# A graph network's first pass adds gathered rows into a table by rank of target, and its first node phase reads the table instead of fetching rows

## The chip, the cores and the metric

The kernel runs on one core of one Trainium2 chip, in one launch. The core has five engines with queues of their own: PE (matrix products, results in PSUM), DVE (vector work), ACT (pointwise functions and copies), POOL or GpSimd (which issues the indirect transfers here) and SP (which issues plain transfers). They run at the same time and wait for one another by semaphores only. The metric is device time in microseconds; less is better.

## What is computed

Four layers over a graph of 6250 nodes and 106250 edges (sorted by target `dst`), each followed by a residual sum and a layer norm over 128 features. The change concerns the first:

```python
x = _layernorm(x + _L0_gnn_ref(x, edge_index, L0_gnn_weight), axis=-1)
...
msgs = x[src]
agg_sum = jax.ops.segment_sum(msgs, dst, num_segments=n)
agg_mean = agg_sum / jnp.maximum(counts, 1.0)[:, None]
h = jnp.concatenate([x, agg_mean], axis=-1)
return h @ weight
```

The later layers take a maximum over each target's messages (a small network of both ends and an edge weight), a gated convolution, and attention with four heads.

## The kernel before

Edges are padded to 106496, which is 832 tiles of 128 edges, and four tiles make a batch (208 batches). Nodes are 49 tiles of 128, in 13 groups of up to four tiles. Passes over edges and phases over nodes alternate, each closed by a barrier of all engines: `edges_sum`, `nodes(0)`, `edges_max`, `nodes(1)`, and so on.

In the first pass (`edges_sum`) GpSimd's queue is `gatherer`: for each tile one indirect DMA brings 128 rows of `x` by `src` into `gath`, a ring of eight batches (line 521). Before a batch it waits until PE has used the batch eight earlier (`room(gp, s_free, n, depth)`), and from batch 32 on each batch has a further wait, `(s_turn, 11, SET_UP)`, that holds it some 11 tiles behind PE. PE transposes each batch into PSUM (`turn`, line 585); DVE runs a segmented running sum over the 512 edges, which a mask of bytes from memory resets at each new target (`scan`, line 639); PE turns the sums back (`ret`, line 627); ACT copies them to SBUF (line 657) and stores them to a table `run` in memory. SP loads the masks (line 807) and fills another table, `seed`, with zeros (line 397, 52 transfers of 1 MB).

Two other works share that pass. At its start `Setup` loads weights and targets, makes masks on DVE (lines 328 to 346), and PE transposes all of `x` (line 314) with copies by ACT. In its first half `NodeEdges` counts each node's edges: DVE makes two tables of ones and zeros (lines 421 and 423), PE multiplies them (line 436). At the half, `tensor_after` and `vector_after` turn the counts into indices, `has`, and the reciprocal `mean`. In the second half, x W0x is added to `x` three groups at a time (lines 595 and 611).

In the node phase (`nodes_on` with layer 0) GpSimd first fetches each node's last running sum from `run`, 49 indirect transfers (line 1483), and then scatters 49 tiles of a new table into `seed` (line 1569). The other engines take the 13 groups in an order written out in `steps`, with a lag for each piece of work: DVE scales the rows (`prep`, line 1661), PE transposes them and multiplies by W0a (lines 1598 and 1611), DVE adds `x` and takes statistics (lines 1681, 1490, 1493, 1499), ACT normalises (line 1511), PE transposes the new x and makes the next layer's tables (lines 1622 and 1632), ACT copies these (line 1759), SP and GpSimd send them out.

`need`, `room` and `landed` are waits on semaphores; `pipeline` runs its pieces in the order of its list for each batch, each with a lag; `Chain` (`link`) waits for each instruction's own end.

## Time and profile before

| | us |
|---|---|
| median of 3 runs | 5207.69 (5198.79 to 5208.72) |
| the profiled execution's own time | 5200.82 |
| its span, from first to last instruction | 5198.9 |
| gathers of the first pass, first to last start | 5.29 to 1056.05 |
| first gather of the second pass | 1197.05 |

The span is that of the profiled execution alone. Busy shares over the span mix stages with different limits: four passes with 832 gathers or none, and four node phases. So what concerns the change is read from the first 1200 us, by engine and by stage. The mean granted clock of PE over the span is 0.681 of full speed.

### The profile page before, as it was taken

The numbers are of one execution on the slowest core, as the hardware profiler recorded it, in microseconds if no ns is written. First come the engines' busy times: TensorE is split into PE (matmuls) and PEld (weight loads), VectorE is DVE, ScalarE is ACT, GpSimd is POOL, SyncE is SP. The second block draws the span as 40 slices with busy tenths as digits, with TensorE's granted clock in tenths as the row PEclk, the third lists the DMA queues.
The fourth block names the chain that finished last, engine by engine and source line by source line (L and its number), as shares of the span: only waits on it lengthen the run. The fifth ranks groups of instructions, "written<-read, shape, count | busy, mean of one in ns | idle before, by whom it ended". The sixth has DMA issues, their size and how long they took to land. (4 is left out here: it accounts for less than half of the span.)

```text
span 5198.9 us, 82680 instructions
## 1 busy us (share of the span) xinstructions
PE 3451.3 (66%) x19084; PEld 2648.9 (51%) x19084; DVE 3446.6 (66%) x6723; ACT 1663.5 (32%) x3857; POOL 3879.2 (75%) x4265
## 2 busy tenths in 40 slices
PE   4444444356666666664888888877764787888784
PEld 3333333343444444443666666656653566666662
DVE  6555322235888888873777777779886566666665
ACT  1111111133333333342222222248873122222225
POOL 7777777767777777767777777769877777777773
PEclk7555555568888888885555555569997677777776
DMA  7555555524555555534666666659994677777762
GB/s 227 174 167 175 160 167 175 166 80 149 167 172 169 172 169 171 167 104 136 175 174 174 174 174 173 174 164 316 309 297 141 207 213 217 212 217 215 215 209 70
DMA packets 785645, 946.92 MB, mean 182 GB/s; under 512 B 216039, under 2 KB 500977, under 8 KB 785524
## 3 DMA queue, kind: packets, MB, share of 16 engines
q1 hardware_dynamic: 435604, 397.84, 25.7%
q0 software_dynamic: 144320, 323.10, 23.1%
q10 hardware_dynamic: 205600, 224.71, 12.6%
q8 instruction: 34, 0.56, 0.0%
q14 instruction: 87, 0.71, 0.0%
HBM read 583.78 MB, written 361.50 MB: 182 GB/s over the span
## 5 line engine op out<-in xcount | busy, mean ns | idle before, releaser
L521 POOL DMA_INDIRECT L_gath<-in_x,src x832 | 787.8, 947 | 266.9 <-issue 231.6
L521 POOL DMA_INDIRECT L_gath<-tab,src x832 | 793.0, 953 | 256.4 <-issue 244.7
L521 POOL DMA_INDIRECT L2a_gath<-tab_h,src x832 | 788.2, 947 | 253.7 <-issue 251.2
L521 POOL DMA_INDIRECT L_gath<-tab_kv,src x832 | 787.2, 946 | 253.5 <-issue 221.8
L657 ACT ACTIVATE L_back<-L_pB 128x512 f32<-128x512 f32 x624 | 365.5, 586 | 959.2 <-PE L_pB L627 899.3
L639 DVE TENSOR_TENSOR_SCAN L_acc<-L_mask,L_acc,L_pT 128x512 f32<-128x512 uint8 x207 | 264.7, 1279 | 544.2 <-PE L_pT L585 544.1
L585 PE MATMUL L_pT<-ident,L_gath 128*128 128x128 f32 x832 | 224.4, 423 | 537.9 <-DMA L_gath<-in_x,src 535.9
L627 PE MATMUL L_pB<-ident,L_acc 128*128 128x128 f32 x2496 | 511.2, 344 | 0.8 <-DVE L_acc L778 0.5
L627 PEld LDWEIGHTS L_pB<-ident,L_acc 128*128 128x128 f32 x2496 | 401.8, 181 | 154.9 <-issue 148.5
L585 PEld LDWEIGHTS L_pT<-ident,L_gath 128*128 128x128 f32 x832 | 145.0, 212 | 614.5 <-DMA L_gath<-in_x,src 485.6
L875 PE MATMUL L_pM<-L_hid,w_W 128*128 128x512 f32 x416 | 293.2, 794 | 184.0 <-DVE L_acc L913 182.4
L1014 PEld LDWEIGHTS L2a_pZ<-w_M,L2a_hid 64*128 64x128 f32 x1664 | 370.1, 325 | 79.6 <-issue 79.6
L1014 PE MATMUL L2a_pZ<-w_M,L2a_hid 64*128 64x1 f32 x1664 | 387.8, 351 | 0.0
L923 ACT ACTIVATE L_hid<-L_pre,b 128x512 f32<-128x512 f32 x208 | 150.1, 722 | 665.9 <-DVE L_pre L906 665.1
L890 DVE SCALAR_TENSOR_TENSOR L_sent<-b_W1w,L_weight,L_gath 128x128 f32<-128x128 f32 x832 | 236.0, 345 | 188.8 <-DMA L_gath<-tab,src 188.2
L1104 ACT ACTIVATE L2a_hid<-L2a_pre,m 64x512 f32<-64x512 f32 x208 | 150.1, 722 | 657.8 <-DVE L2a_pre L1057 657.1
L1277 PE MATMUL L_pR<-L_pv,L_same 128*128 128x132 f32 x1664 | 334.3, 363 | 38.7 <-DVE L_pv L1349 36.1
L1050 DVE TENSOR_TENSOR_SCAN L2a_dest<-L2a_same,L2a_dest,L2a_pS 64x512 f32<-64x512 uint8 x207 | 262.7, 1269 | 125.8 <-PE L2a_pS L1001 125.7
L1007 PE MATMUL L2a_pA<-ident,L2a_gath 128*64 128x128 f32 x832 | 215.4, 414 | 166.7 <-DMA L2a_gath<-tab_h,src 165.8
L1322 DVE TENSOR_TENSOR L_prod<-L_pQ,L_gath 128x512 f32<-128x512 f32 x208 | 143.7, 691 | 274.9 <-DMA L_gath<-tab_kv,src 217.9
L1277 PEld LDWEIGHTS L_pR<-L_pv,L_same 128*128 128x128 f32 x1664 | 293.0, 262 | 62.5 <-DVE L_pv L1349 35.6
L1242 PE MATMUL L_pQ<-L_seed,L_same 128*128 128x128 f32 x1664 | 316.8, 349 | 0.0
(293 smaller groups left out, 7738.0 us busy)
## 6 DMA issues: line engine op xcount, KB each, us to landing
run<-L_back ACTq DMA_DIRECT2D x416, 256.0 KB, 3.0
L_seed<-seed SPq DMA_DIRECT2D x416, 256.0 KB, 3.5
run<-L_back ACTq DMA_DIRECT2D x208, 264.0 KB
seed<-L_zeros SPq DMA_DIRECT2D x52, 1024.0 KB
sent<-L2a_gath ACTq DMA_DIRECT2D x208, 256.0 KB, 2.9
L_sent<-sent SPq DMA_DIRECT2D x208, 256.0 KB, 4.3
run<-L_back SPq DMA_DIRECT2D x208, 256.0 KB, 4.6
L_mask<-same SPq DMA_DIRECT2D x104, 256.0 KB, 3.7
```

Source lines behind the costliest of these rows:

```text
L521: gp.indirect_dma_start(out=gath[k][:, t, :], out_offset=None, in_=table, in_offset=bass.IndirectOffsetOnAxis(ap=g["src"][:, tile:tile + 1 ...
L585: m = pe.transpose(pT[k % 2][:, cols(t)], gath[k][:, t, :], g["ident"][:, :])
L627: m = pe.transpose(pB[k % 2][:, cols(t)], acc[k][:, cols(t)], g["ident"][:, :])
L639: v.tensor_tensor_scan(acc[k % SLOTS][:, :], mask[k // SLOTS][:, in_group(k)], pT[k % 2][:, :], start_of(acc, n, k), ALU.mult, ALU.add).th ...
L657: act.activation(rows(back[k][:, :, :]), pB[k % 2][:, :], ACT.Copy).then_inc(s_back, 1)
L875: pe.matmul(pM[k % 2][:, :], w["W2"][:, :], hid[k][:, :], start=True, stop=True).then_inc(s_msg, 1)
L890: a = v.scalar_tensor_tensor(sent[k % SLOTS][:, cols(t)], g["wide"]["W1w"][:, :], weight[:, bass.ds(n * BT + t, 1)], gath[k][:, t, :], ALU ...
L1007: m = pe.transpose(pA[k % 2][H, cols(t)], gath[k][:, t, H], g["ident"][:, :])
L1014: m = pe.matmul(pZ[k % 2][:, t:t + 1], hid[k % SLOTS][:, cols(t)], w["M2"][:, :], start=True, stop=True)
L1050: v.tensor_tensor_scan(dest[k % SLOTS][:, :], same[k // SLOTS][:, in_group(k)], pS[k % 2][H, :], start_of(dest, n, k), ALU.mult, ALU.add). ...
L1242: m = pe.matmul(pQ[k % 2][:, cols(t)], same[k][:, cols(t)], seed[h][:, cols(t)], start=True, stop=True)
L1277: m = pe.matmul(pR[half][:, at:at + W3], same[k][:, cols(t)], pv[k % 2][:, t, :], start=True, stop=True)
```

## The change

Sorted targets number themselves: the rank of an edge's target is the count of changes of target up to it. `Ranks` makes, at the start, each edge's rank within its tile (`local`), each tile's offset from the first tile of its batch (`tile_off`) and each batch's first rank (`batch_base`); the last two go through memory onto one partition each, from where PE and DVE read them into registers with `value_load`. Per batch DVE now makes a table of ones where an edge's rank is a column (`marks`), PE multiplies the gathered rows with it into a window of PSUM at the tile's offset (`into_ranks`), and DVE adds the window of 512 columns to `sums`, a table in SBUF with a column for each rank, at the batch's first rank (`add`). The running sum, the turn back, the copies and stores of `run` and the mask loads of this pass go. GpSimd's further wait goes; it waits for the ring of eight batches alone.

At the half, three products, a scan and some copies give each node's place among the nodes that have edges (`place`, `node_base`). In the node phase the 49 fetches go. For each tile of nodes DVE reads a register and copies 128 columns of `sums` (`win`), PE multiplies them by W0a (`rank_rows`), and a second product with ones at each node's place (`agg`) brings the rows into node order; DVE scales by `mean` while it adds `x`. The diff, cut to its core (declarations and index tables are left out):

```diff
--- before.py
+++ after.py
...
+class Ranks:
+
...
+    def sync_first(self, sp):
+        rows_of = lambda a: a.rearrange("(p i) -> p i", p=RANK_ROWS)
+        sp.dma_start(self.now[:, :], rows_of(self.d["dst"][1:1 + EP])).then_inc(self.s_rows, 16)
+        sp.dma_start(self.prev[:, :], rows_of(self.d["dst"][0:EP])).then_inc(self.s_rows, 16)
+
+    def sync_lines(self, sp):
+        sp.wait_ge(self.s_base, 1)
+        sp.dma_start(self.g["batch_base"].rearrange("(p t) -> p t", p=RANK_ROWS), self.base_i[:, 0, 0:RANK_TILES // BT]).then_inc(self.s_kept, 16)
+        sp.dma_start(self.g["tile_off"].rearrange("(p t) -> p t", p=RANK_ROWS), self.base_i[:, 1, :]).then_inc(self.s_kept, 16)
+        sp.wait_ge(self.s_kept, 32)
+        sp.dma_start(self.batch_base[:, :], self.g["batch_base"].unsqueeze(0)).then_inc(self.s_line, 16)
+        sp.dma_start(self.tile_off[:, :], self.g["tile_off"].unsqueeze(0)).then_inc(self.s_line, 16)
+
+    def tensor_first(self, pe, tri, s_tri, s_id, pR, p_before):
+        pe.wait_ge(s_tri, 2)
+        pe.wait_ge(self.s_cum, 1)
+        pe.matmul(p_before[0:RANK_ROWS, 0:1], tri[0:RANK_ROWS, 0:RANK_ROWS], self.cum[:, RANK_TILES * P - 1:RANK_TILES * P], start=True, stop=True).then_inc(self.s_before, 1)
+        pe.wait_ge(s_id, 2)
+        pe.wait_ge(self.s_local, 1)
+        for j in range(RANK_TILES):
+            m = pe.transpose(pR[j // BT][:, j % BT * RANK_ROWS:(j % BT + 1) * RANK_ROWS], self.mark[:, cols(j)], self.g["ident"][0:RANK_ROWS, 0:RANK_ROWS])
+        m.then_inc(self.s_turned, 1)
+
+    def vector_first(self, v, pR, p_before):
...
+        v.wait_ge(self.s_rows, 32)
+        link(v.tensor_tensor(self.mark, self.now[:, :], self.prev[:, :], ALU.not_equal))
+        v.tensor_tensor_scan(self.cum, self.mark, self.mark, 0.0, ALU.add, ALU.max).then_inc(self.s_cum, 1)
+        v.wait_ge(self.s_cum, 1)
+        heads = tiled(self.cum)[:, :, 0]
+        v.tensor_tensor(tiled(self.mark), tiled(self.cum), heads.unsqueeze(2).to_broadcast([RANK_ROWS, RANK_TILES, P]), ALU.subtract).then_inc(self.s_local, 1)
+        v.wait_ge(self.s_before, 1)
+        link(v.tensor_copy(self.before[:, :], p_before[0:RANK_ROWS, 0:1]))
+        link(v.tensor_scalar(self.base[:, 0, :], heads, self.before[:, 0:1], -1.0, ALU.add, ALU.add))
+        batched = lambda a: a.rearrange("p (b t) -> p b t", t=BT)
...
+        link(v.tensor_tensor(batched(self.base[:, 1, :]), own, own[:, :, 0:1].to_broadcast([RANK_ROWS, RANK_TILES // BT, BT]), ALU.subtract))
+        link(v.tensor_copy(self.base_i[:, 0, 0:RANK_TILES // BT], own[:, :, 0]))
+        v.tensor_copy(self.base_i[:, 1, :], self.base[:, 1, :]).then_inc(self.s_base, 1)
+        v.wait_ge(self.s_turned, 1)
+        by_turn = self.local[:, :].rearrange("e (p j) -> e j p", j=RANK_TILES)
+        for h in range(RANK_TILES // BT):
+            v.tensor_copy(by_turn[:, h * BT:(h + 1) * BT, :], pR[h][:, 0:BT * RANK_ROWS].rearrange("e (j p) -> e j p", j=BT)).then_inc(self.s_lane, 1)
+        v.wait_ge(self.s_lane, RANK_TILES // BT)
...
     def sync_before(self, sp):
...
+    def sync_after(self, sp):
+        sp.wait_ge(self.s_place, 1)
+        sp.dma_start(self.g["place_row"].rearrange("(t p) -> t p", p=P), self.place8[:, :]).then_inc(self.s_row, 16)
+        sp.wait_ge(self.s_row, 16)
+        sp.dma_start(self.g["place"][:, :], self.g["place_row"].unsqueeze(0).to_broadcast([P, NP])).then_inc(self.s_spread, 16)
+        sp.wait_ge(self.s_spread, 16)
...
     def vector_after(self, v):
...
         link(v.tensor_scalar(g["has"][:, :], self.count[:, :], 0.0, None, ALU.is_gt))
+        v.sem_inc(self.s_has, 1)
+        v.wait_ge(self.s_tail, 5)
+        link(v.tensor_scalar(self.near[:, :], self.p_turn[:, 3 * P:3 * P + NT], 1.0, None, ALU.add))
+        v.tensor_tensor(self.near[:, :], self.near[:, :], g["has"][:, :], ALU.mult).then_inc(self.s_near, 1)
+        per_tile = self.p_turn[0:1, 3 * P + HIGH:3 * P + 2 * HIGH]
+        link(v.tensor_tensor_scan(self.sofar[:, :], self.unit_row[:, :], per_tile, 0.0, ALU.mult, ALU.add))
+        link(v.tensor_tensor(self.base[:, :], self.sofar[:, :], per_tile, ALU.subtract))
+        link(v.tensor_copy(g["node_base"][:, :], self.base[:, :]))
+        v.wait_ge(self.s_tail, 6)
+        v.tensor_copy(self.place8[:, :], self.p_count[0:NT, 0:P]).then_inc(self.s_place, 1)
...
         @block.sync
         def _(sp):
             setup.sync_first(sp)
+            ranks.sync_first(sp)
             beside.sync_before(sp)
+            ranks.sync_lines(sp)
             setup.sync_rows(sp)
-            load, fill = group_load(sp, g["same8"], mask, s_mask, s_scan, s_mgo), beside.sync_stage(sp)
-            pipeline(sp, BATCHES, DEEP, [(0, load), (0, fill)])
+            pipeline(sp, BATCHES, DEEP, [(0, beside.sync_stage(sp))])
+            beside.sync_after(sp)
             beside.all_filled(sp)
             setup.sync_last(sp)
 
@@ -572,36 +673,58 @@
...
-            gatherer(gp, g, d["x"], gath, s_gath, s_go, s_turn, [(s_turn, 11, SET_UP)])
+            gatherer(gp, g, d["x"], gath, s_gath, s_go, s_turn, [])
 
         @block.tensor
...
+            ranks.tensor_first(pe, beside.tri, beside.s_tri, setup.s_id, pR, pW[0])
             setup.tensor_first(pe, pX)
...
-            def turn(n, k, r):
+            def into_ranks(n, k, r):
+                need(pe, s_pick, n)
+                room(pe, s_add, n, 2)
+                pe.matmul(pW[k % 2][:, :], beside.nought[:, :], nought_row, start=True, stop=False, skip_group_check=True)
                 landed(pe, s_gath, k, r, BT)
-                room(pe, s_scan, n, 2)
                 for t in range(BT):
-                    m = pe.transpose(pT[k % 2][:, cols(t)], gath[k][:, t, :], g["ident"][:, :])
+                    at = pe.value_load(ranks.tile_off[0:1, bass.ds(n * BT + t, 1)], min_val=0, max_val=BE - P) if t else 0
+                    m = pe.matmul(pW[k % 2][:, bass.ds(at, P)], gath[k][:, t, :], pick[k % SLOTS][:, t, :], start=False, stop=t == BT - 1, skip_group_check=True)
                 m.then_inc(s_turn, 1)
-            ret = on_short(turn_back(pe, g, acc, pB, s_scan, s_back, s_ret))
+            nought_row = beside.nought[:, 0:1].to_broadcast([P, BE])
             beside.tensor_before(pe)
-            pipeline(pe, half, DEEP, [(0, turn), (1, beside.tensor_stage(pe)), (2, ret)])
+            pe.wait_ge(ranks.s_line, 32)
+            pipeline(pe, half, DEEP, [(0, into_ranks), (1, beside.tensor_stage(pe))])
             beside.tensor_after(pe)
+            pe.wait_ge(setup.s_w, 16 * (len(setup.loads) + 9))
             for first, end, parts in stretches:
                 for n in parts:
                     room(pe, s_added, n, 1)
                     for t in tiles_of(n):
                         m = pe.matmul(pX[0][:, cols(t - n * BT)], g["xT"][:, cols(t)], g["w"]["W0x"][:, :], start=True, stop=True)
                     m.then_inc(s_own, 1)
-                pipeline(pe, end, DEEP, [(0, turn), (2, ret)], first=first)
+                pipeline(pe, end, DEEP, [(0, into_ranks)], first=first)
 
...
+            row = beside.row[:, 0:P]
+
+            def marks(n, k, r):
+                room(v, s_turn, n, SLOTS)
+                v.tensor_tensor(pick[k % SLOTS][:, :, :], row.unsqueeze(1).to_broadcast([P, BT, P]),
+                                ranks.local[:, bass.ds(n * BT, BT)].unsqueeze(2).to_broadcast([P, BT, P]), ALU.is_equal).then_inc(s_pick, 1)
+
+            def add(n, k, r):
+                at = v.value_load(ranks.batch_base[0:1, bass.ds(n, 1)], min_val=0, max_val=NP - 1)
+                need(v, s_turn, n)
+                room(v, s_add, n, 1)
+                here = sums[:, bass.ds(at, BE)]
+                v.tensor_tensor(here, here, pW[k % 2][:, :], ALU.add).then_inc(s_add, 1)
+            ranks.vector_first(v, pR, pW[0])
             setup.vector_first(v)
-            scan = running_sum(v, pT, mask, acc, s_turn, s_mask, s_ret, s_scan)
+            v.memset(sums[:, :], 0.0).then_inc(s_zero, 1)
             beside.vector_before(v)
-            pipeline(v, half, DEEP, [(0, beside.vector_stage(v)), (0, scan)])
+            v.wait_ge(s_zero, 1)
+            v.wait_ge(ranks.s_line, 32)
+            pipeline(v, half, DEEP, [(0, marks), (0, beside.vector_stage(v)), (1, add)])
             beside.vector_after(v)
...
@@ -609,13 +732,11 @@
...
-                pipeline(v, end, DEEP, [(0, scan)], first=first)
+                pipeline(v, end, DEEP, [(0, marks), (1, add)], first=first)
 
         @block.scalar
         def _(act):
             setup.scalar_first(act, pX)
-            pipeline(act, BATCHES, SLOTS, [(2, copy_rows(act, back, pB, s_ret, s_back, s_out)), (2, store_rows(act, run, back, s_back, s_out))])
-            all_stored(act, s_out)
...
-def running_sum(v, pT, mask, acc, s_turn, s_mask, s_ret, s_scan):
-
-    def scan(n, k, r):
-        need(v, s_turn, n)
-        landed(v, s_mask, k // SLOTS, r)
-        room(v, s_ret, n, SLOTS)
-        room(v, s_scan, n, 1)
-        v.tensor_tensor_scan(acc[k % SLOTS][:, :], mask[k // SLOTS][:, in_group(k)], pT[k % 2][:, :], start_of(acc, n, k), ALU.mult,
-                             ALU.add).then_inc(s_scan, 1)
-    return scan
...
-        fetch_rows(gp, index, table, got, s_got, s_go)
+        if layer:
+            fetch_rows(gp, index, table, got, s_got, s_go)
...
+        def rank_rows(n, k, r):
+            need(pe, s_win, n)
+            room(pe, s_aT, n, 1)
+            for t in range(count(n)):
+                m = pe.matmul(pA[:, cols(t)], win[k][:, t, :], w["W0a"][:, :], start=True, stop=True)
+            m.then_inc(s_turn, 1)
...
             if layer == 0:
                 need(pe, s_aT, n)
+                need(pe, s_agg, n)
                 for t in range(count(n)):
-                    m = pe.matmul(pY[:, cols(t)], aT[k][:, cols(t)], w["W0a"][:, :], start=True, stop=True)
+                    m = pe.matmul(pY[:, cols(t)], agg[k][:, t, :], aT[k][:, cols(t)], start=True, stop=True)
...
-        steps(NB, NSLOTS, {0: [(0, turn_agg), (4, turn_new), (1, result), (5, tables)],
+        steps(NB, NSLOTS, {0: [(0, rank_rows), (4, turn_new), (1, result), (5, tables)],
...
         def prep(n, k, r):
...
             if layer == 0:
-                v.tensor_tensor(sums, mine, over(g["mean"][:, span(n)], m), ALU.mult).then_inc(s_agg, 1)
+                room(v, s_turn, n, NSLOTS)
+                for t in range(m):
+                    at = v.value_load(g["node_base"][0:1, n * BT + t:n * BT + t + 1], min_val=0, max_val=NP - 1)
+                    ins = v.tensor_copy(win[k][:, t, :], g["sums"][:, bass.ds(at, P)])
+                ins.then_inc(s_win, 1)
+                room(v, s_y, n, NSLOTS)
+                v.tensor_scalar(rows(agg[k][:, 0:m, :]), g["place"][:, flat(n)], g["lane1"][:, 0:1], None, ALU.is_equal).then_inc(s_agg, 1)
             else:
...
                 need(v, s_y, n)
                 room(v, s_xn, n, NSLOTS)
-                ins = v.tensor_tensor(mine, pY[:, 0:m * P].rearrange("p (t f) -> p t f", t=m), g["x"][:, span(n), :], ALU.add)
+                if layer == 1:
+                    ins = v.tensor_tensor(mine, pY[:, 0:m * P].rearrange("p (t f) -> p t f", t=m), g["x"][:, span(n), :], ALU.add)
+                else:
+                    for t in range(m):
+                        tile = n * BT + t
+                        ins = v.scalar_tensor_tensor(y[k][:, t, :], pY[:, cols(t)], g["mean"][:, tile:tile + 1], g["x"][:, tile, :], ALU.mult, ALU.add)
```

## Rows read from the trace of the kernel before

**Rows 1.** The page: busy time of each engine, and the gathers' group (busy, mean ns | idle before)
```profile
span 5198.9 us, 82680 instructions
PE 3451.3 (66%) x19084; PEld 2648.9 (51%) x19084; DVE 3446.6 (66%) x6723; ACT 1663.5 (32%) x3857; POOL 3879.2 (75%) x4265
...
L521 POOL DMA_INDIRECT L_gath<-in_x,src x832 | 787.8, 947 | 266.9 <-issue 231.6
```
**Rows 2.** GpSimd's waits, 0 to 1200 us (total us, times, longest)
```profile
POOL L_gath L521 <- issue: 232.2, 762, 0.3
POOL L_gath L521 <- PE L_pT L585: 32.3, 71, 9.4
```
**Rows 3.** GpSimd's timeline (start, us, ..., idle before and what ended it)
```profile
49.48 0.94 POOL L521 DMA_INDIRECT L_gath<-in_x,src  x1 [1.81 <-PE L_pT L585]
...
551.77 0.94 POOL L521 DMA_INDIRECT L_gath<-in_x,src  x1 [9.45 <-PE L_pT L585]
...
1056.05 0.94 POOL L521 DMA_INDIRECT L_gath<-in_x,src  x1 [0.30 <-issue]
...
1197.05 0.99 POOL L521 DMA_INDIRECT L_gath<-tab,src  x1 [3.19 <-POOLq L123]
```
**Rows 4.** Windows of the first node phase: stretch, length, busy us of each engine
```profile
1069.60:1131.00 61.40, 33.04 (x168) 28.81 (x169) 24.92 (x97) 24.92 (x55) 46.49 (x49) 0.69 0.26 69
1131.00:1193.90 62.90, 31.94 (x128) 24.71 (x127) 11.43 (x53) 25.28 (x59) 48.21 (x49) 0.72 0.27 86
```
**Rows 5.** DVE's timeline, first product of the node phase
```profile
1075.99 0.69 DVE L1661 TENSOR_TENSOR N_agg<-N_got,mean 128x512 f32<-128x512 f32 x1 [6.91 <-DMA N_got<-run,last]
```
**Rows 6.** ACT's timeline: the last table copy of groups 0, 7 and 12
```profile
1105.61 0.60 ACT L1759 ACTIVATE N_comb<-N_pT 128x512 f32<-128x512 f32 x1 [0.27 <-PE N_pT L1632]
...
1153.51 0.60 ACT L1759 ACTIVATE N_comb<-N_pT 128x512 f32<-128x512 f32 x1 [0.18 <-PE N_pT L1632]
...
1181.80 0.38 ACT L1759 ACTIVATE N_comb<-N_pT 128x256 f32<-128x256 f32 x1 [0.87 <-PE N_pT L1632]
```
**Rows 7.** PE's timeline at the start, the half, the pass's end and the node phase
```profile
47.10 0.33 PE L314 MATMUL L_pX<-ident,x 128*128 128x128 f32 x1
...
532.39 0.54 PE L436 MATMUL L_pH<-L_hoth,L_hotl 128*128 128x49 bf16 x8
...
548.57 2.08 PE L595 MATMUL L_pX<-w_W0x,xT_early 128*128 128x128 f32 x8 [0.78 <-DVE x L611]
...
1060.58 1.11 PE L585 MATMUL L_pT<-ident,L_gath 128*128 128x128 f32 x4 [4.84 <-DMA L_gath<-in_x,src]
...
1142.38 0.66 PE L1622 MATMUL N_pX<-ident,x 128*128 128x128 f32 x4 [2.45 <-ACT x L1511]
```
**Rows 8.** DMA issues, 1060 to 1200 us (KB each, us to landing)
```profile
tab<-N_comb SPq DMA_DIRECT2D x1, 64.0 KB, 1.6
```
**Rows 9.** DVE's groups by shape in the first pass, 5 to 1057 us
```profile
L421 DVE TENSOR_TENSOR L_hotl<-L_row,dlow 128x1024 bf16<-128x1024 f32 x104 | 124.7, 1199 | 0.0
...
L423 DVE TENSOR_TENSOR L_hoth<-L_row,dhigh 128x392 bf16<-128x392 f32 x104 | 57.7, 555 | 0.0
...
L611 DVE TENSOR_TENSOR x<-L_pX,x 128x512 f32<-128x512 f32 x12 | 8.3, 692 | 20.1 <-PE L_pX L595 20.0
...
L639 DVE TENSOR_TENSOR_SCAN L_acc<-L_mask,L_pT 128x512 f32<-128x512 uint8 x1 | 1.2, 1220 | 20.1 <-PE L_pT L585 20.1
L330 DVE TENSOR_TENSOR same_c<-L_dst 128x832 uint8<-128x832 int32 x1 | 1.0, 1024 | 12.1 <-DMA L_src<-in_src_row 12.1
```
**Rows 10.** Windows, 20 to 30 us (POOL count before PE's clock, DMA share, GB/s)
```profile
20.00:30.00 10.00, 1.94 (x8) 1.57 (x8) 8.39 (x15) 0.00 (x0) 7.87 (x8) 1.00 1.13 337
```
**Rows 11.** DVE's groups by shape over the whole span
```profile
L1490 DVE BATCH_NORM_STATS2 N_st<-N_y 128x6 f32<-128x128 f32 x196 | 42.5, 280 | 1.6
...
L1852 DVE SCALAR_TENSOR_TENSOR N_y<-N_sums,N_rest,N_pY 128x128 f32<-128x128 f32 x49 | 13.4, 342 | 5.1 <-PE N_pY L1822 5.0
...
L1649 DVE MEMSET N_comb<- 128x256 f32 x7 | 1.9, 272 | 0.0
```

More of the change, by code:

```diff
@@ L40 @@
 HIGH = NP // P
+RANK_ROWS = 104
+RANK_TILES = TILES // RANK_ROWS
+RANKS = NP + BE
 def need(eng, sem, n):
@@ L202, in build @@
             g["xT"] = early.enter_context(nc.sbuf_tensor("xT_early", [P, NT * P], F32))
-            edges_sum(nc, d, g)
-            nodes(nc, g, 0, out)
+            with ExitStack() as first:
+                for name, shape, dtype in (("sums", [P, RANKS], F32), ("node_base", [1, NT], I32), ("place", [P, NP], U8), ("lane1", [P, 1], F32)):
+                    g[name] = first.enter_context(nc.sbuf_tensor("f_" + name, shape, dtype))
+                edges_sum(nc, d, g)
+                nodes(nc, g, 0, out)
             edges_max(nc, d, g)
@@ L543, in edges_sum @@
         gath, s_gath, s_go = edge_buffers(ph, D)
-        mask = [ph.sb(f"mask{k}", [P, GE], U8) for k in range(2)]
-        acc = [ph.sb(f"acc{k}", [P, BE]) for k in range(SLOTS)]
-        back = [ph.sb(f"back{k}", [P, BT, D]) for k in range(SLOTS)]
-        pT = [ph.ps(f"pT{k}") for k in range(2)]
-        pB = [ph.ps(f"pB{k}") for k in range(2)]
-        s_turn, s_scan, s_ret, s_back = (ph.sem(n) for n in ("turn", "scan", "ret", "back"))
-        s_mask, s_out = ph.slot_sems("mask", 2), ph.slot_sems("out", SLOTS)
-        run = g["run"].rearrange("(p t) f -> p t f", p=P)
-        pX = [ph.ps("pX"), pT[1]]
-        setup, beside = Setup(ph, d, g), NodeEdges(ph, d, g)
+        pick = [ph.sb(f"pick{k}", [P, BT, P]) for k in range(SLOTS)]
+        pW = [ph.ps(f"pW{k}") for k in range(2)]
+        pR = [ph.ps(f"pR{k}") for k in range(2)]
+        s_turn, s_pick, s_add, s_zero = (ph.sem(n) for n in ("turn", "pick", "add", "cleared"))
+        pX = [ph.ps("pX"), pW[1]]
+        setup, beside, ranks = Setup(ph, d, g), NodeEdges(ph, d, g), Ranks(ph, d, g)
         half = beside.STEPS
-        s_own, s_added, s_mgo = ph.sem("own"), ph.sem("added"), ph.sem("mgo")
+        s_own, s_added = ph.sem("own"), ph.sem("added")
+        sums = g["sums"]
         turns = [half + j * 2 * DEEP for j in range(5)] + [BATCHES]
```

53 lines of the change are left out of this document (43 added, 10 removed).

## Prediction

> **What bounds the kernel now.** I read the page first. GpSimd is the busiest engine of the span, and it does little else than issue indirect transfers [rows 1]. Its waits come next: over the first pass and the first node phase nearly every gap before a gather is 0.30 us of its own issuing, and only 32.3 us in 71 gaps stand against PE; the longest is 9.4 us [rows 2]. So the first pass is a stream of 832 gathers spaced 0.947 + 0.30 = 1.247 us [rows 1, 2], or 4.99 us for a batch of four. No faster engine makes it shorter; only its stalls can go.
>
> GpSimd's timeline has the stalls [rows 3]: 1.81 us at 49.48, where the ring of eight batches is full before PE has begun, and 9.45 us at 551.77, while PE and DVE do the counts at the half. After the last gather (1056.05) come the first node phase, and the next pass at 1197.05. By stage [rows 4], GpSimd fetches 49 rows in 61.4 us and then scatters 49 rows in 62.9 us, one queue, one after the other. It looks as if 61 us could go. The other engines' timelines say otherwise: DVE's first product of the phase starts at 1075.99 [rows 5], ACT's copies that finish a group's table stand at 1105.61 (group 0), 1153.51 (group 7) and 1181.80 (group 12) [rows 6]. From group 0 to 7 that is 47.9 us, 6.84 per group, more than the 4 x 1.284 = 5.14 that four scatters take. Most of that stretch is no longer paced by fetches: PE stands 2.45 us in each step waiting for ACT's x [rows 7], a ring of PE, ACT and DVE of its own. Under the 125 us of GpSimd lies a chain of 106 us from first product to last table.
>
> **The change, part by part.** Its own time is the profiled execution's 5200.82 us (span 5198.9); the median of the three runs is 5207.69, 6.9 higher. I work out a difference and take it from the median.
>
> The unknown is the read of a table into a register (v): three per batch on PE, one per batch on DVE, four per group on DVE in the node phase. The trace has none. From below, 0.3 us: the gap that GpSimd's sequencer needs between gathers, with no data read [rows 2]. From above, 1.6 us: the shortest landing of a small DMA, which also goes to memory and reports back [rows 8]. I take 0.7, their geometric mean, since a read goes there and back without a descriptor; both ends stay in the range.
> The Trainium skill, page "DMA: Bandwidth & Descriptors", section "Latency and other measured facts", puts the floor of a tensor_load at about 600 ns; no run here shows one yet. With that as v the same sum would give an estimated gain of 24 us instead of 20.
>
> PE, first half. Per batch the four transposes, the four turns back and DVE's scan go. In their place: one zeroing of 512 columns (at most 0.7: eight counting matmuls of 49 columns, 392 in all, take 0.54), four real products, each two instructions as at L595 (eight in 2.08), and three reads; the count's 0.54 stays [rows 7]. If the reads run while PE multiplies, a batch takes 0.7 + 3v + 0.52 for the last product + 0.54 = 1.76 + 3v = 3.9 us; it reaches 4.99 at v = 1.08. If they don't overlap it is 3.3 + 3v and reaches 4.99 at v = 0.56. I take the first: matmuls are pipelined here already. So PE stays under the gathers.
>
> DVE, first half: marks 0.69, the two hot tables 1.20 + 0.56, add 0.69 (512 columns from PSUM, as L611) and v make 3.8 us against 4.99 [rows 9]. Hidden. DVE holds in `add` for PE's batch, with the next marks behind it; two PSUM banks cover that.
>
> SP: mask loads go, and with them the only thing that paced the 52 fills of 1 MB (their wait on the scan). They now run back to back behind `sync_lines` and `sync_rows`. In the stretch 20 to 30 us the DMA engines were full at 337 GB/s and GpSimd still got eight gathers out in 10 us [rows 10], so I cost the fills at nothing; the cover is the ring of eight batches, 40 us. The stores of runs, 256 KB a batch, go too: nothing waited for them but the last.
>
> Start: DVE idles 20.1 us before its first scan [rows 9]. Into that go the not-equal (1.26, from 1.02 for 832 columns), a scan over 1024 (2.4, twice the 1.22 of 512), subtraction, small steps, the wait for PE's eight turns and two copies (about 8 in all), clearing 6784 columns (7.2, from 272 ns for 256 [rows 11]), half a microsecond of small ones and marks(0) 0.7, all 2.5 later because two more loads of 416 KB come first (0.85 MB at 337 GB/s): 18.9, it just fits. PE's setup transposes, ending at 47.4 [rows 7], move by the same 2.5, and the first batch takes 3v + 0.5 = 2.6 instead of 1.1. The queue resumes 4 us later: **-4**. The two DMA round trips of `sync_lines` end near 33 us, well before 47; behind them on SP wait only `sync_rows` and fills.
>
> Half: from PE's last counts (532.39) to the last of the three groups of own rows (548.57 + 2.08) some 18 us pass [rows 7]; the added products, scan and copies (seven small DVE steps, two trips to PE) make it about 22. The old rule held GpSimd 11 gathers behind PE, 13.7 us; the ring alone allows 32, 40 us. The 9.45 us stall shrinks to an ordinary 0.30: **+9**. In steady state that rule cost nothing, since its gaps are the same 0.30.
>
> Between last gather and node phase: today 1056.05 to 1075.99, 19.9 us, with scan, turn back, copy, store and four fetches in it. After: 4.53 to PE's start [rows 3, 7], 2.6 for the batch, 0.85 for add, about 1 for the phase's end (estimate): 9.0. **+11**.
>
> Inside the node phase: 49 fetches go from GpSimd, but the steps stay in their order. A DVE step is now four reads with their copies (4v + 0.2), the place mark 0.5, four scaled adds 1.2, statistics 1.3, the inverse 0.34 and hops: 3.8 + 4v = 6.6 [rows 11]. So two steps of 3.5, three of 6.6 and 5 to table 0: 31.8 us (30.2 today); seven steps of 7.0, DVE and the old ring nearly equal: 49; group 7 to 12 as today 28.1; then what GpSimd has still to scatter, 5.2, and 3.15 to the next pass. 117.3 against 121.1 today (1075.99 to 1197.05): **+4**. The 61 us of fetches leave a queue that was not the last to finish by much.
>
> Sum: -4 + 9 + 11 + 4 = 20 us, 5200.8 to 5180.8 for the profiled execution, 5207.7 to **5188** for the median. A measurement of this kernel tells about 0.2%, 10.4 us, from no change.
>
> **Rivals.**
> A, reads are nearly free: with v = 0.1 to 0.3 the DVE step is about 5 us and the node phase falls to the old ring of 6.84; start, boundary and phase give 31 to 37 us in all: 5171 to 5177. That the full 61 us come off would need steps under 5.1 us, which PE's 2.45 us wait per step speaks against [rows 7]. For A: a read moves four bytes; against it: they must come back before the next address is known.
> B, the other side: PE becomes the bound of the first pass. Place: `into_ranks`; it decides from 1.08 us per read, or from 0.56 if reads and products do not overlap. Price: at 0.7 without overlap 5.42 - 4.99 = 0.43 us on 104 batches, 45 us, 25 net: 5233. At 1.3 with overlap 5.66 in the first half (70 us), 5.12 in the second (13), and a node phase of 9-us steps (-22): about 5300. Speaking for it: three reads in order between products; against: 1.1 us of slack at my v.
> C, reads of about 1 us: PE still fits, but DVE steps of 7.8 us lengthen the node phase by 8; 5 to 8 us gain remain: 5201, no change.
>
> **How the numbers follow.** Forecast 0.47 (its own range 5172 to 5197, v between 0.35 and 0.9), A 0.13, B 0.23, C 0.17. Range 5160 to 5260: the bottom takes in A and a PE clock that rises with the fuller PE, the top the nearer half of B; beyond it lie about 0.12 above and 0.04 below. Faster is forecast and A, 0.60; same most of C, 0.16; slower B and the rest of C, 0.24.
>
> **What would show it.** Right: the last gather issued near 1051, no gap above 1 us at the half, node phase near 117 us with GpSimd waiting for ACT's tables between scatters, PE waiting for landed rows in the pass. Wrong: GpSimd gaps put down to PE's product throughout the first half (B); scatters back to back at 1.29 us (then GpSimd still bounds the node phase and I mis-sized the steps); gathers longer than 0.95 us while the fills run; a first gap at the ring's end far above 6 us.

## The result and the profile after

The changed kernel takes 5193.16 us (median of 8 runs, 5189.28 to 5199.23) beside 5206.77 for the kernel before (8 runs, 5198.79 to 5209.44): ratio 0.9977, 95% interval 0.9966 to 0.9988, a gain of 13.6 us where 20 were predicted. A second measurement (the run `after_again`, called the repeat below) gave 0.9965 (0.9951 to 0.9979). The profiled execution took 5192.85 us, its span 5191.1.

GpSimd's waits of the changed kernel, 0 to 1200 us (total us, times, longest), answer to [rows 2]:
```profile
POOL L_gath L623 <- issue: 228.0, 748, 0.3
POOL seed L1681 <- ACT N_comb L1890: 59.4, 11, 44.4
POOL L_gath L623 <- PE L_pW L690: 39.8, 96, 10.8
```
The wait against PE has not become smaller (39.8 us against 32.3): 95 of its 96 pieces are ordinary gaps of 0.30 us, and the one long piece has moved. GpSimd's timeline of the changed kernel, answering to [rows 3]:
```profile
59.73 0.95 POOL L623 DMA_INDIRECT L_gath<-in_x,src  x1 [10.85 <-PE L_pW L690]
...
1058.82 0.95 POOL L623 DMA_INDIRECT L_gath<-in_x,src  x1 [0.30 <-issue]
1104.13 1.03 POOL L1681 DMA_INDIRECT seed<-N_comb,first  x1 [44.36 <-ACT N_comb L1890]
...
1182.41 0.99 POOL L623 DMA_INDIRECT L_gath<-tab,src  x1 [3.29 <-POOLq L126]
```
The first stall is 10.85 us and not 1.81; at the half there is none; the last gather is issued 2.8 us later than before, and yet the next pass begins 14.6 us earlier, at 1182.41. GpSimd stands idle for 44 us in the node phase and then waits for a table before nearly every group.

DVE's timeline of the changed kernel: the first step of the ranks, the first marks, the first copies of windows (answering to [rows 5]):
```profile
21.74 1.23 DVE L400 TENSOR_TENSOR f_sums<-L_rnow,L_rprev 104x1024 f32<-104x1024 int32 x1 [21.59 <-DMA L_rprev<-in_dst]
...
50.95 0.69 DVE L712 TENSOR_TENSOR L_pick<-L_row,L_rlocal 128x512 f32<-128x512 f32 x1
...
1068.99 0.23 DVE L1781 COPY N_win<-f_sums 128x128 f32 x1 [0.65 <-issue]
1069.73 0.23 DVE L1781 COPY N_win<-f_sums 128x128 f32 x1 [0.51 <-issue]
```
From copy to copy it is 0.73 us, 0.51 of it a gap that waits for nothing the profile shows: the read of the register, as the gap goes in `node_fixed` below, which makes no reads. ACT's timeline of the changed kernel, the last table copies of groups 0 and 1 (answering to [rows 6]): they are 6.17 us apart, and so are the others up to group 7.
```profile
1102.59 0.60 ACT L1890 ACTIVATE N_comb<-N_pT 128x512 f32<-128x512 f32 x1 [0.27 <-PE N_pT L1752]
...
1108.76 0.60 ACT L1890 ACTIVATE N_comb<-N_pT 128x512 f32<-128x512 f32 x1 [0.27 <-PE N_pT L1752]
```
PE's timeline of the changed kernel, first at the start (a transpose of x that waits for ACT, and the last one), then while the fills run, then long after them:
```profile
44.85 1.12 PE L322 MATMUL L_pX<-ident,x 128*128 128x128 f32 x4 [14.55 <-ACT xT_early L313]
...
52.91 0.33 PE L322 MATMUL L_pX<-ident,x 128*128 128x128 f32 x1 [0.20 <-ACT xT_early L313]
...
152.94 0.60 PE L686 MATMUL L_pW<-L_nought 128*128 128x512 bf16 x1
...
155.33 0.79 PE L690 MATMUL L_pW<-L_pick,L_gath 128*128 128x128 f32 x2 [0.78 <-issue]
156.96 0.79 PE L690 MATMUL L_pW<-L_pick,L_gath 128*128 128x128 f32 x2 [0.84 <-issue]
...
157.90 0.60 PE L686 MATMUL L_pW<-L_nought 128*128 128x512 bf16 x1
...
401.14 3.42 PE L690 MATMUL L_pW<-L_pick,L_gath 128*128 128x128 f32 x8 [0.70 <-DMA L_gath<-in_x,src]
```
Two products (one tile) take 0.79 us both times, but while the fills run a tile follows the last after 1.63 us, later after 0.86 (3.42 for four). The batch takes 157.90 - 152.94 = 4.96 us, just under the 4.99 that GpSimd needs for four gathers. The windows of the changed kernel (stretch, length, busy us of PE, weight loads, DVE, ACT and GpSimd, then PE's clock, DMA share, GB/s) show what differs: not the clock (0.50, the level of 1.2 GHz, in both), but the DMA engines, full at 313 GB/s.
```profile
60.00:240.00 180.00, 127.70 (x649) 95.83 (x648) 111.99 (x155) 0.00 (x0) 136.09 (x145) 0.50 1.07 313
...
300.00:500.00 200.00, 157.05 (x681) 99.06 (x680) 115.77 (x161) 0.00 (x0) 151.22 (x161) 0.50 0.20 53
```

### The profile page after: what moved, and what is told of

It reads as the page before. It is cut to its first block and busy times, and to the rows that moved or that the text cites. A ratio compares the mean times of both kernels' runs of the same rounds, so it can differ in the third digit from the quotient of the medians.

```text
span 5191.1 us, 85531 instructions
## 1 busy us (share of the span) xinstructions
PE 3706.3 (71%) x19356; PEld 2738.9 (53%) x19357; DVE 3476.6 (67%) x7037; ACT 1537.4 (30%) x3649; POOL 3844.1 (74%) x4217
## 5 line engine op out<-in xcount | busy, mean ns | idle before, releaser
L690 PE MATMUL L_pW<-L_pick,L_gath 128*128 128x128 f32 x1664 | 603.0, 474 | 257.1 <-DMA L_gath<-in_x,src 160.4
L690 PEld LDWEIGHTS L_pW<-L_pick,L_gath 128*128 128x128 f32 x1664 | 408.6, 302 | 502.3 <-issue 249.3
L720 DVE TENSOR_TENSOR f_sums<-f_sums,L_pW 128x512 f32 x208 | 143.2, 688 | 541.5 <-PE L_pW L690 541.3
L1386 PE MATMUL L_pR<-L_pv,L_same 128*128 128x132 f32 x1664 | 322.9, 355 | 41.0 <-DVE L_pv L1458 37.8
L1857 ACT ACTIVATE N_aT<-N_pA 128x512 f32<-128x512 f32 (+1 forms) x26 | 14.7, 564 | 1054.7 <-PE N_pA L1710 1035.5
L748 PEld LDWEIGHTS L_pB<-ident,L_acc 128*128 128x128 f32 x1664 | 238.4, 161 | 155.8 <-issue 150.4
L1351 PEld LDWEIGHTS L_pQ<-L_seed,L_same 128*128 128x128 f32 x1664 | 263.3, 241 | 62.4 <-issue 58.1
L748 PE MATMUL L_pB<-ident,L_acc 128*128 128x128 f32 x1664 | 292.2, 306 | 1.0 <-DVE L_acc L887 0.5
```

The source lines that it names most:

```text
L690: m = pe.matmul(pW[k % 2][:, bass.ds(at, P)], gath[k][:, t, :], pick[k % SLOTS][:, t, :], start=False, stop=t == BT - 1, skip_group_check= ...
L748: m = pe.transpose(pB[k % 2][:, cols(t)], acc[k][:, cols(t)], g["ident"][:, :])
L1351: m = pe.matmul(pQ[k % 2][:, cols(t)], same[k][:, cols(t)], seed[h][:, cols(t)], start=True, stop=True)
L1386: m = pe.matmul(pR[half][:, at:at + W3], same[k][:, cols(t)], pv[k % 2][:, t, :], start=True, stop=True)
```

## The experiments

Four groups: the one-line part of the change (GpSimd's further wait, with the fills), the fetches, the register reads, and versions made from what these showed. Ratios are to the kernel before, run on the same chip; the times of two runs compare directly only where the kernel before beside them is the same.

**The wait alone.** The kernel before, with one line changed (`pace_alone`):
```diff
-            gatherer(gp, g, d["x"], gath, s_gath, s_go, s_turn, [(s_turn, 11, SET_UP)])
+            gatherer(gp, g, d["x"], gath, s_gath, s_go, s_turn, [])
```


> The kernel before, with GpSimd's further wait (11 tiles behind PE) alone removed. My theory, as in the prediction: the 9.4 us stall at the half becomes an ordinary gap of 0.3 us and nothing else in the first pass changes; the last gather is issued 9 us earlier than 1056 (near 1047) and the time falls by about 9, to 5198. Rival: the fetches of the node phase wait for the runs, which the running sum and the stores of the half's batches have to bring up first, so that the last gather comes 9 us earlier but the first fetch doesn't, and the time stays at 5207.

Measured: 5187.80 against 5197.47, ratio 0.9981 (0.9971 to 0.9991), 9.7 us less. Its GpSimd waits, 0 to 1200 us:
```profile
POOL L_gath L521 <- PE L_pT L585: 5.5, 8, 3.3
```
The 32.3 us in 71 gaps of [rows 2] have become 5.5 in 8; the last gather is issued at 1047.27 and the next pass begins at 1188.90, 8.2 earlier. The theory holds, the rival falls: one line gives over half of what the whole change gives, as far as ratios with these intervals tell.

**The wait put back** into the changed kernel (`pace_back`, the same edit in reverse).

> The changed kernel with that further wait put back, everything else as changed. My theory: one stall of 9 to 14 us against PE comes back at the half (the half's chain is longer now) and the rest of the pass stays at 4.99 us a batch, so the time is that of the changed kernel plus 9 to 14: 5202 to 5207, and of the changed kernel's gain almost nothing is left. Rival: with the running sum gone the rule holds GpSimd elsewhere too (while the fills run PE needs about as long for a batch as GpSimd), so that stalls of another 5 to 20 us appear between batch 32 and 52: 5210 or more. Second rival: PE is early enough at the half that the rule costs under 3 us.

Measured: ratio 1.0061 (1.0044 to 1.0078), 5227.70 us. Its GpSimd timeline:
```profile
200.16 0.94 POOL L623 DMA_INDIRECT L_gath<-in_x,src  x1 [17.71 <-PE L_pW L690]
...
592.85 0.94 POOL L623 DMA_INDIRECT L_gath<-in_x,src  x1 [15.09 <-PE L_pW L690]
```
My theory falls: the half's stall is 15.1 us where I said 9 to 14, and 17.7 stand where the rule begins, at batch 32, with four of 1.2 to 2.8 behind it up to 254 us and three of 1.1 to 3.2 where x W0x is added. Together 48.5 us over 1 us each; the rival had the place right and the price too low.

**The fills spread** over the pass (`fill_paced`), in place of 52 transfers one behind the other:
```diff
-            pipeline(sp, BATCHES, DEEP, [(0, beside.sync_stage(sp))])
+            beside.fills(sp, s_turn)
...
+        for m in range(GROUPS):
+            stored(sp, self.s_fill, m % 2, m // 2)
+            if m:
+                sp.wait_ge(s_turn, 3 * m)
+            sp.dma_start(seed[:, m * GT:(m + 1) * GT, :], ...).then_inc(self.s_fill[m % 2], 16)
```


> The changed kernel, with the 52 fills of zeros spread over the pass (one for every three batches that PE has finished) and not one behind the other. My theory: the fills' 312 GB/s are what slows PE's register reads in the first 260 us, so a tile there takes 0.86 us from the start, as it does later, and not 1.55; the first batch ends about 2.7 us earlier and GpSimd's first stall falls from 10.9 to about 8; the rest is covered by the ring, so the time falls by 2 to 3 us only (5190). Rival: the tile's 1.55 us in that stretch have another cause (the first half's counts between the batches, or the reads themselves): then they stay, and so does the time. Second rival: spread fills meet the gathers for 780 us and lengthen each by some ns: the time rises by 2 us or more.

Measured: ratio 0.9972 (0.9963 to 0.9982). PE's waits, 60 to 240 us, are now put down to landing rows in part, and its issue gaps fall from 52.1 us (the changed kernel) to 22.8; the DMA engines move 135 GB/s there instead of 313:
```profile
PE L_pW L698 <- issue: 22.8, 41, 1.0
PE L_pW L698 <- DMA L_gath<-in_x,src: 19.9, 18, 3.5
```
Late in that stretch (at 152.72 us) eight products take 3.44 us, as in quiet. GpSimd's first stall is 7.5 us. So the fills are the cause of the slow tiles, but the time doesn't differ from the changed kernel's by more than can be told.

**Both together** (`pace_fills`: the wait put back, and the fills spread).

> The changed kernel with GpSimd's further wait put back (as in 'pace_back') and with the fills spread over the pass (as in 'fill_paced'). My theory of the 17.7 us stall at batch 32 and the smaller ones up to 254 us in 'pace_back': PE starts late, and with its reads slowed by the fills it can't catch up, so it is almost a whole ring behind when the rule begins. With the fills spread, PE has caught up long before: no gap over 1 us between 60 and 540 us, while the 15 us at the half and the 1 to 3 us where x W0x is added stay: 18 to 22 us more than 'fill_paced', near the kernel before (ratio 0.999 to 1.003), and 20 us or more below 'pace_back'. Rival: the rule itself leaves PE too little room once it makes the products, whatever the fills do: the stall at batch 32 and those behind it stay, ratio about 1.006.

Measured: ratio 1.0015 (1.0006 to 1.0025), by the ratios some 22 us above `fill_paced` and 24 below `pace_back`. No gap over 1 us stands between 60 and 540 us; those at the half (15.1) and at x W0x (3.0, 4.4, 3.1) stay. That settles the 17.7 us: PE starts late in both runs (first stalls of 9.5 and 7.1 us), and only while the fills slow it can it not catch up. At 4.96 us a batch, 17.7 us are 3.6 batches more than the rule allows PE to be behind (an estimate).

**The fetches alone.** The kernel before without its 49 fetches; DVE scales rows that are in SBUF already (`no_fetch`; the first layer's aggregate is left out):
```diff
-        fetch_rows(gp, index, table, got, s_got, s_go)
+        if layer:
+            fetch_rows(gp, index, table, got, s_got, s_go)
...
-            mine, sums = got[:, span(n), :], agg[k][:, 0:m, :]
+            mine, sums = (got if layer else g["x"])[:, span(n), :], agg[k][:, 0:m, :]
```


> The kernel before, with the 49 fetches of the first node phase left out; DVE scales the node's own rows there, so the aggregate of the first layer is missing. It asks what the fetches alone are worth. My theory, as in the prediction: under GpSimd's 125 us lies a chain of PE, ACT and DVE of 106 us, so the next pass starts 12 to 26 us earlier than 1197 (4 to 8 us of it the wait for the first fetched group) and not more: 5182 to 5195 against 5207. Rival, by the view of GpSimd's queue: the 61 us of fetches come off whole, the next pass starts near 1136, 5146.

Measured: ratio 0.9949 (0.9932 to 0.9965), 5173.16 us. GpSimd's timeline of that run:
```profile
1089.71 1.03 POOL L1570 DMA_INDIRECT seed<-N_comb,first  x1 [32.47 <-ACT N_comb L1761]
...
1173.02 0.98 POOL L521 DMA_INDIRECT L_gath<-tab,src  x1 [3.20 <-POOLq L123]
```
The next pass begins 24.0 us earlier, not 61: GpSimd waits 32 us for the first table, and then for the others. The chain of PE, ACT and DVE is what the queue was hiding: my theory holds (12 to 26 us said), the rival of 61 falls.

**The node phase's reads** left out (`node_fixed`: windows at fixed columns):
```diff
-                    at = v.value_load(g["node_base"][0:1, n * BT + t:n * BT + t + 1], min_val=0, max_val=NP - 1)
+                    at = (n * BT + t) * P
```


> The changed kernel with the four reads per group of the first node phase left out: DVE copies windows at fixed columns (wrong rows, the same work otherwise). My theory: the copies of a group then follow each other in 0.3 us instead of 0.73, DVE's step falls from 6.2 to about 4.3 us, but from table 0 on the ring of PE and ACT (turn of the new x, result, tables, copies, normalising) still takes 6.2 us or more per group, so that only the five steps ahead of table 0 get shorter: 8 to 10 us in all, 5184 against the changed kernel's 5193. Rival 1: DVE is what paces all 13 groups, and all reads are on the path: 0.5 us for each of 49, 24 us, 5169. Rival 2: the reads are hidden by waits of DVE: no gain.

Measured: ratio 0.9940 (0.9923 to 0.9956). The next pass begins at 1171.66, 9.4 us ahead of the repeat of the changed kernel (1181.05). Counted from each run's last gather, table 0 comes 12.4 and 10.6 us earlier than in the two profiles of the changed kernel, and the next pass 9.0 and 11.7. DVE's timeline of `node_fixed`, the four copies of a group and the scaled adds of two groups:
```profile
1067.27 0.63 DVE L1781 COPY N_win<-f_sums 128x128 f32<-128x128 f32 x4
...
1099.05 1.12 DVE L1812 SCALAR_TENSOR_TENSOR N_y<-N_pY,mean,x 128x128 f32<-128x128 f32 x4 [1.68 <-PE N_pY L1731]
...
1105.22 1.12 DVE L1812 SCALAR_TENSOR_TENSOR N_y<-N_pY,mean,x 128x128 f32<-128x128 f32 x4 [1.68 <-PE N_pY L1731]
```
Without reads four copies take 0.63 us and follow each other every 0.13, so a read adds 0.73 - 0.13 = 0.60 us to a copy. The groups are still 6.17 us apart, now with DVE waiting 1.68 us for PE: the ring of PE and ACT takes just as long. The reads cost only ahead of table 0, as expected.

**PE's reads** left out (`pe_fixed`: products at fixed offsets in the window):
```diff
-                    at = pe.value_load(ranks.tile_off[0:1, bass.ds(n * BT + t, 1)], min_val=0, max_val=BE - P) if t else 0
+                    at = t * P
```


> The changed kernel with PE's reads left out: each tile's product goes to a fixed offset in the window (wrong columns, the same work otherwise). My theory: it is the register reads that the fills slow down, so a tile's period in 100 to 240 us falls from 1.55 us to 0.86 or less with the fills unchanged, PE waits for landed rows there, the first batch ends 2 to 3 us earlier and GpSimd's first stall is that much shorter; the rest is under the gathers: 5190. Rival: it is not the reads but what else reaches PE through the DMA engines: the period stays above 1.3 us and so does the stall. Second rival: the reads cost the pass more than its trace shows: 5180 or less.

Measured: ratio 0.9955 (0.9938 to 0.9971). PE's waits of that run, 60 to 240 us, and one of its later batches:
```profile
PE L_pW L690 <- DMA L_gath<-in_x,src: 69.3, 30, 4.2
```
```profile
403.13 2.07 PE L690 MATMUL L_pW<-L_pick,L_gath 128*128 128x128 f32 x8 [2.12 <-DMA L_gath<-in_x,src]
```
With the fills as before (312 GB/s) PE now waits for rows: it is the reads that the full DMA engines slow. In quiet a batch's products take 2.07 us without reads and 3.42 with them, 0.45 us for each of three reads. The 2 to 3 us off GpSimd's first stall that I expected did not come (8.24 against 8.38 in the repeat), but the run can't price the reads there: its rows for the ranks landed later (DVE's first step at 24.59, in the repeat at 21.94), and PE waited 2.72 us for DVE's first marks.

**Another start** (`start`): SP loads the rows for the ranks right behind the indices; DVE's masks move to batch 56, PE's transposes of x to batch 72, Setup's rows behind the fills.
```diff
+            sp.dma_start(g["src"][:, :], d["src"]).then_inc(setup.s_src, 16)
+            ranks.sync_first(sp)
+            beside.sync_before(sp)
             setup.sync_first(sp)
-            ranks.sync_first(sp)
-            beside.sync_before(sp)
             ranks.sync_lines(sp)
-            setup.sync_rows(sp)
             pipeline(sp, BATCHES, DEEP, [(0, beside.sync_stage(sp))])
+            setup.sync_rows(sp)
...
-            setup.tensor_first(pe, pX)
...
-            pipeline(pe, half, DEEP, [(0, into_ranks), (1, beside.tensor_stage(pe))])
+            pipeline(pe, 72, DEEP, [(0, into_ranks), (1, beside.tensor_stage(pe))])
+            setup.tensor_first(pe, pX)
+            pipeline(pe, half, DEEP, [(0, into_ranks), (1, beside.tensor_stage(pe))], first=72)
```


> The changed kernel, with the start in another order: SP loads the rows for the ranks right behind the indices; DVE makes ranks, clears the table and begins with the marks, and does the masks (Setup) only at batch 56; PE transposes x at batch 72, with a bank of its own for it; SP stores Setup's rows behind the fills. Nothing is left out. My theory: PE's first batch then ends near 40 us and not at 59, before the ring of eight batches is full at 49, so that GpSimd's first stall of 10.9 us goes; the two blocks moved (11 us of DVE, 25 us of PE) fit into the ring's 40 us each: 10 to 11 us less than the changed kernel, 5182. Rival: PE runs so close to the gathers' pace while the fills run (4.97 against 4.99 us a batch) that it doesn't get ahead again, and the 25 us of PE at batch 72 come back as a stall of 10 us or more there: no gain. Second rival: the rows land no earlier since the weights' loads take the DMA engines: a gain of 3 us at most.

Measured: ratio 0.9942 (0.9926 to 0.9959), 5168.83 us. DVE's timeline there, and GpSimd's waits to 1050 us:
```profile
12.57 1.23 DVE L399 TENSOR_TENSOR f_sums<-L_rnow,L_rprev 104x1024 f32<-104x1024 int32 x1 [12.43 <-DMA L_rprev<-in_dst]
...
32.25 0.69 DVE L713 TENSOR_TENSOR L_pick<-L_row,L_rlocal 128x512 f32<-128x512 f32 x1 [1.49 <-DMA L_rtile_off<-tile_off]
```
```profile
POOL L_gath L622 <- PE L_pW L689: 20.1, 66, 0.3
```
The rows land 9.2 us earlier, the marks begin 18.7 earlier, and no gap of the pass against PE is longer than 0.3 us: both rivals fall. The moved transposes took 9.6 us of PE where I said 25. The last gather is issued at 1047.04 (1058.82 and 1054.77 in the two profiles of the changed kernel), the next pass begins at 1174.12, 8.3 and 6.9 us earlier; the ratios give 12 to 18, each with an interval of 6 to 9 us either way.

**GpSimd copies the windows** (`node_pool`: `start`, and in the node phase):
```diff
+            for n in range(NB):
+                for t in tiles_of(n):
+                    at = gp.value_load(g["node_base"][0:1, t:t + 1], min_val=0, max_val=NP - 1)
+                    ins = gp.tensor_copy(win[:, t, :], g["sums"][:, bass.ds(at, P)])
+                ins.then_inc(s_win, 1)
...
-        steps(NB, NSLOTS, {0: [(0, copy_agg), (5, keep_tables), (4, copy_new), (2, root), (3, norm)],
+        steps(NB, NSLOTS, {0: [(0, copy_agg), (2, root), (3, norm), (5, keep_tables), (4, copy_new)],
```


> The kernel of the run 'start' with two more changes in the first node phase, nothing left out: GpSimd, which stands idle there for 44 us, reads the columns and copies all 49 windows (into a buffer of their own), so that DVE's step loses reads and copies (3 us); and ACT normalises before it copies the tables, so that PE and ACT no longer wait for each other in one step. My theory: GpSimd takes about 0.8 us per window, 39 us for all, just ahead of the groups that use them; table 0 comes 8 us earlier, groups follow in 5.1 to 5.6 us instead of 6.2 to 7.8, limited by the four scatters; the phase falls from 117 us to 95 to 102, the time by 15 to 22 against 'start', to 0.991 of the kernel before. Rival: reads and copies on GpSimd take 1.5 us or more each: 74 us or more, then the windows themselves pace the groups, the scatters queue behind them, and the phase is 117 us or longer.

Measured: ratio 0.9912 (0.9895 to 0.9928), 5153.68 us. Tables follow each other in 4.52 us; GpSimd's copies take 0.66 us each, and its scatters no longer wait for more than 0.7 us. They begin at 1092.0, 10 us after table 0, behind the copies. Two things changed at once, the copies' engine and ACT's order. As `node_fixed` made DVE's step shorter and left the groups at 6.17 us, the copies alone do not explain 4.52; what each is worth was not tested.

**Copies shared out** (`node_split`: GpSimd copies groups 1 to 8, DVE group 0 and 9 to 12).

> The kernel of the run 'node_pool', with the copies of the windows shared out: GpSimd makes those of groups 1 to 8 (32 windows, 0.66 us each, 21 us) before table 0 is there, DVE those of groups 0 and 9 to 12. Nothing is left out. In 'node_pool' the scatters began 10 us after table 0, behind GpSimd's own copies, and ran back to back. My theory: GpSimd now ends its copies 21 us into the phase, before table 0 (23 us), the 49 scatters run back to back behind table 0 (62.9 us), the next pass starts 9 to 11 us earlier than in 'node_pool': ratio to the kernel before 0.989 to 0.990. Rival: DVE's reads in the last four groups make steps of 6.2 us there, longer than the four scatters of a group (5.1), and GpSimd waits again: 4 to 6 us of it are lost.

Measured: ratio 0.9906 (0.9891 to 0.9921), 5147.61 us. GpSimd's timeline:
```profile
1078.14 0.43 POOL L1686 COPY N_win<-f_sums 128x128 f32 x1 [0.36 <-issue]
1082.04 1.04 POOL L1693 DMA_INDIRECT seed<-N_comb,first  x1 [3.46 <-ACT N_comb L1905]
...
1149.21 0.99 POOL L622 DMA_INDIRECT L_gath<-tab,src  x1 [3.63 <-issue]
```
The copies end before table 0, the scatters run on with one gap of 1.5 us, and the next pass begins 8.6 us earlier than in `node_pool`; by the ratios the two can't be told apart. From table 0 on the scatters now bound the phase.

**The changed kernel again** (`after_again`), with `node_split` and `pace_fills` in one measurement, beside the same runs of the kernel before.

> The changed kernel itself, once more, on the chip of these runs, so that the versions made from it have a measurement of it beside them. Expected: the ratio found first, 0.9977 (0.9966 to 0.9988); if the mean gather of the first pass (946 ns there) and the loss behind the first node phase differ between executions and not between kernels, the profile's later passes stand 14 us ahead of the kernel before all the way.

Measured: 5178.28 against 5195.24, ratio 0.9965; `node_split` is 30.7 us below it. Its gathers of the third pass, whose code no version changes, and under them those of the changed kernel's first profile (busy, mean ns | idle before):
```profile
L623 POOL DMA_INDIRECT L2a_gath<-tab_h,src x832 | 788.0, 947 | 253.6 <-issue 251.2 <-PE L2a_pA L1116 2.4
```
```profile
L623 POOL DMA_INDIRECT L2a_gath<-tab_h,src x832 | 790.0, 949 | 253.9 <-issue 252.9 <-PE L2a_pA L1116 0.9
```
Same kernel, 2 ns more per gather. Over the three later passes the gathers take 2374.5 us in the first profile, 2366.1 in the repeat and 2368.4 in the kernel before. These 6.1 us are most of why the first profile ends only 7.8 us ahead of before's though its second pass began 14.6 us earlier; they differ between executions of one kernel. In the repeat that pass begins 16.0 us earlier.

## Why the prediction was right, and where not

The direction and the mechanism held: the time came from the half, the boundary and the node phase, and the start gave some back. The size came out near because errors of the terms partly cancel. Term by term, predicted and measured:

- **Half, +9**: +9.2; no gap is left there. That the old rule "cost nothing" in steady state was right for the kernel before, whose gain `pace_alone` shows. Not foreseen: in the changed kernel the same rule would cost 48.5 us. All of the change but that line makes the kernel slower (1.0061); the two edits are not a sum.
- **Boundary, +11**: from last gather to first copy 10.2 us against 19.9 [rows 3, 5]: +9.8. The batch after landing takes 3.4 us of products where I said 2.6.
- **Node phase, +4**: 1068.99 to 1182.41 is 113.4 us against 121.1: +7.6, in the repeat +4.9. A read with its copy takes 0.73 us, near the 0.75 in my sum, but by two errors: the read adds 0.60 and not 0.7, the copy 0.13 and not 0.05. Table 0 is ready at 34.2 us (31.8 said). Then groups follow in 6.17 us where I said 7.0, and that is the clock more than the change. The 6.84 of [rows 6] is a mean: in the kernel before, four of the seven steps take 6.2 us at a granted clock of 1.00 (2.4 GHz) and three 7.7 to 7.8 at a mean of 0.78, with part of the step at the lower level, 1.2 GHz; PE's work there takes 5.0 to 5.6 us instead of 3.7 to 3.9. The first profile has no such step up to group 7, the repeat has two (7.7 and 7.8 us, 0.79). So 3 to 5 us of the +7.6 are luck.
- **Start, -4**: the mis-sized term, -10.3 (-8.0 in the repeat). I let the two added loads delay everything by 2.5 us and priced the first batch at 2.6. PE's transposes ended at 53.24, 3.3 later than I said: PE waited 14.55 us for ACT's first copies of them, which stand behind ACT's loads of the weights and began at 44.20, in the kernel before at 38.82. DVE's chain did not "just fit" either: the ranks' rows land behind Setup's loads, so that its first step began at 21.74 and not 2.5 but 8.6 us later than its first mask before (13.17), and the first marks ended at 51.64, some 4 us later than I said. In the repeat these marks came last: PE, done with the transposes, waited 1.61 us for them. The first batch took 5.3 us, and 3.4 with the fills spread (`fill_paced`): the rest was slowed reads. A first gap far above 6 us was one of my signs of being wrong. `start` shows that the order of loads and of Setup is the cause: with it changed the stall is gone.
- **PE's batch, 3.9 us**: in quiet 0.60 + 3.42 + 0.54 = 4.6 of busy instructions, overlapping at their ends; with the fills 4.96. The eight products take 2.07 us without reads (`pe_fixed`). If a read on PE took the 0.60 us that one adds on DVE, three would make it 2.07 + 1.80 = 3.87 with no overlap, and 0.52 + 1.80 = 2.32 with all of it (estimates); 3.42 was measured. So a read overlaps the products only in part, nearer to the assumption that I did not take, and PE fitted in quiet since a read adds 0.45 us, below the 0.56 that I named for that one. A read on PE by itself was not measured.
- **Fills, nothing**: true of the time as far as `fill_paced` can tell, and the cover was the ring, as I said; but only just. PE ran at 4.96 us against 4.99, so that rival B came within 0.03 us per batch in the first 250 us. I gave 1.1 us of slack.
- **The 61 us of fetches**: 24 at most come off (`no_fetch`), since the chain under them stays.

Sum: -10.3 + 9.2 + 9.8 + 7.6 = 16.3 against 20; of this the first trace shows 14.6, as its gathers are 3 ns longer throughout the pass. In the repeat -8.0 + 9.2 + 9.9 + 4.9 = 16.0, which is what its trace shows. The measured medians gave 13.6 and 17. Rivals A and C fall with a read of 0.60 us. The PE clock that I let the bottom of the range take in did not rise while the gathers ran (0.50 before and after in most of the pass). The Trainium skill's page "DMA: Bandwidth & Descriptors", section "Latency and other measured facts", gives about 600 ns as the floor of a tensor_load. The trace agrees on DVE, if the page means the same instruction: a read adds 0.60 us there, 0.51 of it a gap. The gap on GpSimd is 0.37 us (0.66 less the copy's 0.29) and a read adds 0.45 on PE behind its products, both less than the page's figure; there the measurement decides. Full DMA engines more than double the last: a tile then takes 1.63 us and not 0.86.

What stays open: why the full DMA engines slow a read on PE (only that they do was shown), why ACT's loads of the weights took 5 us longer at the start (the added loads run beside them), and what the difference between the two ratios of the changed kernel is due to; their intervals overlap.

## What to carry to other kernels

Before a wait is put in or taken out, look at how far the engine it waits for is behind at that moment: the same rule cost 9 us where PE kept up and 49 where PE had started late and ran at the pace of its feed. When work is taken from a queue, time the chain that lay under it before counting the queue's busy time as a gain. And an order of loads at the start decides what the first ring hides: moving work that nobody needs yet behind the first batches brought the last gather 8 to 12 us forward, a good part of what the whole change gave. A mean step, such as the 6.84 us here, should be taken apart step by step before it is called a limit.

## What the runs showed that was not expected

A register read is not free, nor the same everywhere: it leaves a gap of 0.37 us on GpSimd and of 0.51 on DVE, where it adds 0.60, and adds about 0.45 on PE between products; with the DMA engines at 312 to 314 GB/s a tile with a read takes some 1.6 us on PE, at 53 GB/s 0.86. GpSimd copies 128 x 128 from SBUF in 0.29 us where DVE takes 0.23, so GpSimd, which stood idle for 44 us there, could take such copies over while it waited (`node_split`).
